# Attention over gathered lists: the destination row added to half of the gathered rows by TensorE and ScalarE

**Trace summary.** One profiled execution on the slowest core, in us unless ns is written; L12 is line 12 of the kernel. 1 busy time (PEld: TensorE's weight loads), 2 busy tenths in 40 slices (PEclk: granted clock), 3 DMA queues, 4 the chain that ended last, 5 costly groups with the idle time before them and its releaser, 6 DMA issues. The chain is left out here.

```text
span 6202.9 us, 78929 instructions
## 1 busy us (share of the span) xinstructions
PE 2063.9 (33%) x17719; PEld 1749.2 (28%) x17720; DVE 3131.3 (50%) x5322; ACT 818.4 (13%) x1147; POOL 3144.0 (51%) x3337
## 2 busy tenths in 40 slices
PE   2001122110000535666664366887577100000001
PEld 1001122110000425555553366777562000000000
DVE  9315777775534457888883344555444222222221
ACT  0201122211058101111110000000014000000000
POOL 0364765667730046555441665654100477777774
PEclk9999999999955667888885565666789555555555
DMA  9320000000059434333221232232229322222221
GB/s 411 131 28 14 6 6 5 5 5 3 3 196 325 171 75 69 74 70 68 60 50 28 48 46 43 50 48 56 115 101 398 63 47 56 55 54 48 52 48 36
DMA packets 360096, 490.94 MB, mean 79 GB/s; under 512 B 242335, under 2 KB 266144, under 8 KB 360016
## 3 DMA queue, kind: packets, MB, share of 16 engines
q0 software_dynamic: 118144, 135.58, 13.9%
q1 hardware_dynamic: 225072, 271.66, 13.0%
q10 hardware_dynamic: 16800, 82.74, 3.2%
HBM read 367.28 MB, written 122.44 MB: 79 GB/s over the span
## 5 line engine op out<-in xcount | busy, mean ns | idle before, releaser
L1724 POOL DMA_INDIRECT gathered<-TAB,gat_idx x1000 | 969.4, 969 | 317.5 <-issue 313.3
L880 POOL DMA_INDIRECT PAIR<-pair,pair_at x876 | 864.6, 987 | 395.8 <-issue 395.8
L2212 POOL DMA_INDIRECT e_rows<-FEATURES,e_idx x876 | 842.5, 962 | 275.8 <-issue 266.7
L1782 PE MATMUL banks<-at_z,ident 128*128 128x156 f32 (+1 forms) x4900 | 826.1, 348 | 246.5 <-DVEq L1918 246.5
L1782 PEld LDWEIGHTS banks<-at_z,ident 128*128 128x128 f32 x4900 | 817.1, 251 | 253.2 <-issue 253.2
L2320 DVE TENSOR_TENSOR e_z<-e_rows,e_attr 128x512 f32 x116 | 80.5, 694 | 927.3 <-DMA e_rows<-FEATURES,e_idx 859.3
L808 PE MATMUL banks<-differs,ident_b 128*128 128x32 bf16 (+6 forms) x3642 | 191.9, 221 | 805.4 <-DVEq L752 805.4
L2391 PE MATMUL banks<-ident,oxt 128*64 128x128 f32 x25 | 6.8, 417 | 1326.3 <-ACT oxt L2379 1326.3
L808 PEld LDWEIGHTS banks<-differs,ident_b 128*128 128x128 bf16 x3642 | 183.5, 119 | 811.0 <-issue 811.0
L1702 POOL DMA_INDIRECT own<-TAB,nidc x52 | 49.4, 951 | 659.8 <-DVEq L1903 400.1
L2391 PEld LDWEIGHTS banks<-ident,oxt 128*64 128x64 f32 x25 | 3.3, 157 | 1327.6 <-issue 1326.5
(11 more groups left out here) (412 smaller groups left out, 4388.1 us busy)
## 6 DMA issues: line engine op xcount, KB each, us to landing
PAIR<-fill ACTq DMA_DIRECT2D x25, 3200.0 KB, 34.7
rows<-PAIR SPq DMA_DIRECT2D x100, 800.0 KB
prow<-PAIR SPq DMA_DIRECT2D x25, 3200.0 KB
at_codes<-CODES SPq DMA_DIRECT2D x50, 768.0 KB
KEPT<-A SPq DMA_DIRECT2D x25, 800.0 KB, 14.6
A<-KEPT SPq DMA_DIRECT2D x25, 800.0 KB, 22.0
gathered<-TAB,gat_idx POOLq DMA_INDIRECT x1000
PAIR<-pair,pair_at POOLq DMA_INDIRECT x876, 2.1
```

Source lines behind the costliest of these rows:

```text
L880: pool.indirect_dma_start(g["PAIR"], at, pair[:, k, c, :], None, bounds_check=OFF - 1, oob_is_err=False).then_inc(rest_out if j else first ...
L1724: pool.indirect_dma_start(G[:, b, c, :], None, left, at).then_inc(g_in[b], 16)
L1782: mm = pe.matmul(bank(g, 4)[:, 0:wd], g["ident"][:, :], z[:, b, k, :], start=(k == 0), stop=(k == NS - 1))
L2212: pool.indirect_dma_start(G[:, k, c, :], None, table, at).then_inc(g_in[q], 16)
```

**Timings so far.**

| what | value |
|---|---|
| time, median of 3 runs | 6198.65 us (6197.7 to 6203.76) |
| the profiled execution's own time, its span | 6204.75 us, 6202.9 us |
| busy over the span: VectorE, GpSimd, TensorE, ScalarE | 50%, 51%, 33%, 13% |
| 155 us of layer 1 (2790 to 2945): busy VectorE, TensorE, GpSimd | 135.73, 102.48, 83.97 us; granted clock 0.86 |
| 155 us of layer 2 (3875 to 4030): busy VectorE, TensorE, GpSimd | 84.05, 125.70, 97.89 us; granted clock 0.61 |

**Reference program.**

```python
def _gatv2_conv(x, src, dst, Wl, bl, Wr, br, att, bias, Hh, Cc):
    s, d = _add_self_loops(src, dst)
    xl = (x @ Wl + bl).reshape(N, Hh, Cc)
    xr = (x @ Wr + br).reshape(N, Hh, Cc)
    e = jax.nn.leaky_relu(xl[s] + xr[d], NEG_SLOPE)
    logits = jnp.einsum('ehc,hc->eh', e, att)
    m = jax.ops.segment_max(logits, d, num_segments=N)
    a = jnp.exp(logits - m[d])
    denom = jax.ops.segment_sum(a, d, num_segments=N)
    a = a / (denom[d] + 1e-16)
    out = jax.ops.segment_sum(xl[s] * a[:, :, None], d, num_segments=N)
    return out.reshape(N, Hh * Cc) + bias
```

**Patch.** VectorE adds the right row to the first 12 list columns only (`LV`). For the other 12, TensorE waits for the gathers, puts the right row into a PSUM bank (three bfloat16 pieces) and adds the gathered rows by a float32 product with the identity, in 4 groups of 3 columns in layer 1 and 2 groups of 6 in layer 2; ScalarE copies each group to `at_z`. This stands in TensorE's and ScalarE's order right behind the picked columns of the same tile. VectorE releases `own_free` after its half, and `g_free` when all copies are done; the logits of the list columns come in two halves.

```diff
+LV = LB // 2
...
-    ng = LS // gw
+    ng, nl = LS // gw, (LB - LV) // gw
...
+            def own_first(out, b):
+                for third in range(3):
+                    row = own_thirds[:, b, third, :].unsqueeze(1).to_broadcast([P, gw, wd])
+                    pe.matmul(out, g["ident_b"][:, :], row, start=(third == 0), stop=False, skip_group_check=True)
+
+            def add_gathered(t, b, i):
+                pe.reg_add(gathered[b], gathered[b], list_halves(pe, g, t) * (LH * 16))
+                wait_count(pe, g_in[b], pe.snap(gathered[b], min_val=1, max_val=T * LB * 16), g["pe_turns"])
+                wait_count(pe, blank[b], i * (2 * (LB // LH - 1)) + 2 * (LB // LH - 1), g["pe_turns"])
+                for k in range(nl):
+                    wait_count(pe, z_copied, t * (ng + nl) + ng + k + 1, g["pe_turns"])
+                    out = bank(g, (b * (ng + nl) + ng + k) % ZB)[:, 0:gw * wd]
+                    own_first(out, b)
+                    rows = G[:, b, LV + k * gw:LV + (k + 1) * gw, :].rearrange("p k w -> p (k w)")
+                    pe.matmul(out, g["ident"][:, :], rows, start=False, stop=True, skip_group_check=True)\
+                        .then_inc(z_ready, 1)
...
             def tile(t, b, i, last):
                 extras(pe, prev, nx, sum_extra)
                 pe.reg_mov(prev, extra_of(pe, g, t))
                 if not last:
                     add_picked(t + 1, 1 - b)
+                    add_gathered(t + 1, 1 - b, i + b)
                 wait_count(pe, wgt_ready, t + 1, g["pe_turns"])
...
-                st.after(dve.tensor_tensor(zb[:, NZ:NS, :], Gb, free_bcast(own_p, LB, 0), ALU.add))
+                st.after(dve.tensor_tensor(zb[:, NZ:NZ + LV, :], Gb[:, 0:LV, :], free_bcast(own_p, LV, 0), ALU.add))
+                dve.sem_inc(own_free, 1)
+                logits(zb[:, NZ:NZ + LV], NZ, NZ + LV)
+                wait_count(dve, z_copied, t * (ng + nl) + ng + nl + ZB, g["v_turns"])
                 dve.sem_inc(g_free[b], 1)
-                dve.sem_inc(own_free, 1)
-                logits(zb[:, NZ:NS], NZ, NS)
+                logits(zb[:, NZ + LV:NS], NZ + LV, NS)
...
-                for k in range(ng):
-                    wait_count(act, z_ready, t * ng + k + 1, g["act_turns"])
-                    act.copy(z[:, b, k * gw:(k + 1) * gw, :].rearrange("p k w -> p (k w)"),
-                             bank(g, k % ZB)[:, 0:gw * wd]).then_inc(z_copied, 1)
+                for k in range(ng + nl):
+                    at = k * gw if k < ng else NZ + LV + (k - ng) * gw
+                    wait_count(act, z_ready, t * (ng + nl) + k + 1, g["act_turns"])
+                    act.copy(z[:, b, at:at + gw, :].rearrange("p k w -> p (k w)"),
+                             bank(g, (b * (ng + nl) + k) % ZB)[:, 0:gw * wd]).then_inc(z_copied, 1)
```

More of the change, by code:

```diff
@@ L1566, in attend @@
     gw = 3 if 6 * wd > 512 else 6
-    ng = LS // gw
-    assert LS % gw == 0 and gw * wd <= 512 and ng % ZB == 0 and NS * heads + hc + wd <= 2 * 512
+    ng, nl = LS // gw, (LB - LV) // gw
+    assert LS % gw == 0 and gw * wd <= 512 and (LB - LV) % gw == 0 and (2 * (ng + nl)) % ZB == 0 and NS * heads + hc + wd <= 2 * 512
     with ExitStack() as ctx:
@@ L1612, in attend @@
         block = ctx.enter_context(nc.Block())
-        O_STEPS, T_STEPS, E_STEPS, X_STEPS = 5, 15, 5, 13
+        O_STEPS, T_STEPS, E_STEPS, X_STEPS = 5, 18, 5, 13
         def tiles(eng, tile):
@@ L1745, in _ @@
             prev, nx = counters(pe, "pe", "pe_turns")
+            gathered = [pe.alloc_register(f"pe_gathered{b}_{s.id}") for b in range(2)]
+            for b in range(2):
+                pe.reg_mov(gathered[b], 0)
+            def own_first(out, b):
[13 more added lines that the diff above has]
+                        .then_inc(z_ready, 1)
             def add_picked(t, b):
@@ L1751, in add_picked @@
                 for k in range(ng):
[L1752 to L1756, removed]
+                    wait_count(pe, z_copied, t * (ng + nl) + k + 1, g["pe_turns"])
+                    out = bank(g, (b * (ng + nl) + k) % ZB)[:, 0:gw * wd]
+                    own_first(out, b)
                     for c in range(gw):
@@ L1772, in _ @@
             add_picked(0, 0)
+            add_gathered(0, 0, 0)
             def tile(t, b, i, last):
@@ L1891, in tile @@
                 st.mark(dve.tensor_copy(own_p, rows[:, 1, :]))
-                wait_count(dve, z_copied, t * ng + ng + ZB, g["v_turns"])
+                wait_count(dve, z_copied, t * (ng + nl) + ng + ZB, g["v_turns"])
                 st.after(dve.tensor_tensor(zb[:, LS, :], rows[:, 0, :], rows[:, 1, :], ALU.add))
```

**Outcome.** The edit hardly moved the run time (+0.48%).

The changed kernel took 6228.98 us (median of 6 runs, 6228.19 to 6236.28) against 6199.09 us before in the same session. The ratio is 1.0048, 95% interval 1.0035 to 1.006: slower by about 30 us, inside the stated range, in the forecast direction, but well under half of the +73 us forecast. The profiled execution has a span of 6226.8 us.

The account below looks back on a forecast made before the run. VectorE paced layer 1 and gathers layer 2, but TensorE's in-order wait for gathered rows before each sum would now cost time: 6199 + 20 (layer 1) + 53 (layer 2) = 6272 us, range 6195 to 6335.

Parts of the forecast that it names:

- Main cause: TensorE, in program order, waits for the next tile's gathered rows before the current tile's sum: +20 us layer 1, +53 layer 2.
- The half add: Layer 1 VectorE: half of the 4.05 us row add goes, split logits return 0.4; about 37.5 us a tile, from 39.09.
- Layer 1, +20 us forecast: VectorE's finish waits for a sum ending near 2889, wanted at 2885; on average +0.8 us on 25 tiles.
- Layer 2, +53 us forecast: Sum begins after the next tile's gathers land; 35.7 us a tile against 33.46, +2.2 us on 24 tiles.
- The loop: Layer 2, sum to next sum over two tiles: 17 + 32 of gathers + 4.5 + sum of 18 = 71.5 us.
- the gather loop: Layer 2: add waits for gathers, next gathers for the add to free own rows; 33.46 us, losing half of 1.78.
- its sum term: Layer 2 TensorE sum of 21.14 us, shortened to about 18 if it starts at the higher clock.
- counter-case: Whole sum at higher clock, half its time in layer 2; gathers and VectorE set the pace: 6137 us; chance of faster 0.15.

**Why the forecast had the direction right and the size wrong.**

**Main cause, as forecast.** The change made the kernel slower because TensorE, in program order, waits for the next tile's gathered rows before it sums the current tile, and VectorE's finish, which takes the sum out and completes the tile, waits for that sum: 251 us of such waiting against 46 before. With that wait alone taken out, and a constant added in place of the gathered rows, the changed kernel took 6144.68 us: the wait costs 84 to 88 us (by the times, or by the ratios to the kernel before in each session), and everything else about the change gains 58 (ratio 0.9907). The wait also delays the copies of the added groups: VectorE's second half of the logits stood 53 us for them in the changed kernel, and not at all with the wait taken out. Put alone into the kernel before, the wait gave 6307.87 us against 6202.56. The Trainium skill's page "PSUM — Partial Sum Buffer", section "Engine vs sequencer instructions", says that matmuls start and complete in program order. The traces agree: no sum started ahead of the add that precedes it, even where TensorE idled 12.73 us for the rows and the weights of the waiting sum had been ready for more than 10 of them.

**The half add, mis-sized by little.** The forecast was that VectorE alone would need about 37.5 us a tile in layer 1, 1.6 us under before. Without the wait a tile with 20 gathers takes 37.83 us; with it the quickest tiles of layer 1 take 37.7 us, where nothing holds VectorE up.

**Layer 1, +20 us forecast, +7.6 measured** (1028.9 against 1021.3 us from the first to the last add). The stall was there on tiles with 24 and 20 gathers (+0.8 and +1.4 us a tile), but tiles with 16 gain 1.0 us each. The forecast named the tiles with short lists as free of the wait, but its mean of +0.8 us a tile gave them no credit for the shorter add; the mean was +0.3.

**Layer 2, +53 us forecast, +24.6 measured** (891.2 against 866.6 us). This is the step that failed: "a sum of 21.14 us, shortened to about 18 if it starts at the higher clock: 71.5 us, 35.7 a tile". The loop is sum, finish, next add, next gathers, two groups, next sum, and it spans two tiles. The sums took 11.13 us on average (all but the last tile's). Put into the same loop that is 71.5 - 7 = 64.5 us for two tiles, 32.3 a tile, no longer more than the gather loop of 33.46 - 0.9. So tiles with 20 gathers went from 33.32 to 32.73 us, where +2.2 was forecast, and tiles with 24 from 39.37 to 38.65. With 16 gathers the loop has 5 us less of gathers, 59.5 us for two tiles or 29.8 a tile, against 28.39 before: 30.32 was measured. The loop fits; its sum term did not. It was also worked out for a tile with 20 gathers and put on all 24: with 24 gathers and a sum of 18 us it gives 38.3 us, no more than the gather loop there (39.37 - 0.9), and with 16 it gives 33.3, against 28.39 before. Added up list by list, a sum of 18 us would still have cost some 50 us, so that this shortcut did no harm, by luck. What is left of the loss in layer 2 is the tiles with 16 gathers (12 us) and the last ones with 12 (7 us), the tiles with extra blocks at its start (5 us over three tiles), and the end: from the last add to the last finish it takes 43.86 us instead of 34.47. Tiles with 24 and 20 gathers gain 8 us together.

**Why the sum was short.** In the profile before, the sum of layer 2 came after 5 to 12 us of idling on most tiles and took 21.14 us; in the changed kernel it follows the added products without a gap and takes 11.05 us on most tiles. One sum of each (window and its length; busy time and count of TensorE, weight loads, VectorE, ScalarE, GpSimd; granted clock; DMA share; GB/s):

```profile
3920.00:3941.00 21.00, 21.00 (x99) 21.00 (x100) 7.64 (x13) 0.00 (x0) 12.82 (x15) 0.50 0.32 50
3949.74:3960.80 11.06, 11.05 (x99) 10.91 (x97) 2.52 (x5) 0.85 (x3) 8.31 (x10) 1.00 0.16 27
```

The granted clock is 0.50 through the long sum and 1.00 through the short one, the two levels of 1.2 and 2.4 GHz, and over 155 us of layer 2 it rose from 0.61 to 0.81. With the wait put alone into the kernel before, and so no products between it and the sum, the sums averaged 20.98 us. The Trainium skill's page "TensorE: Matmul & The Clock Gate", Part 1, describes these two levels and says that recent activity decides between them; the trace agrees on the levels, with 21.14 us at 0.50 against 11.05 us at 1.00, but the 21 us of the sum's own passes did not bring the higher one. The forecast had this as its counter-case, with the whole sum at the higher clock, but tied to it that the sum would no longer hold anything up, 6137 us. The first half came true and the second did not: the sum still started too late. That 6137 us is close to the 6144.68 us without the wait is in part luck: there the sums of layer 2 were long on about half of the tiles, and it was the missing wait, not the clock, that let the gather loop and VectorE set the pace.

**Two repairs that show what else bounds it.** Giving TensorE the half that is gathered first took the finish's wait from 251 to 62 us, but branches for the second count cost VectorE about 1.9 us a tile in layer 1: 6208.02 us against 6211.0, no faster than before (ratio 0.9996). Putting the sum ahead of the gathered rows gained 30 us in layer 1 and lost 86 in layer 2, where a sum after an idle stretch takes 21.14 us and now delays the copies that VectorE needs: 6254.88 us against 6211.0.

**What to carry to other kernels.**

Work moved to an engine with idle time also carries its waits into that engine's program order: look at what stands behind it and who needs that, before counting busy time. When two loops compete, work out each for the shortest and the longest tile, not for one typical tile. And take TensorE's durations from rows that follow the same neighbour as in the new order: a gap ahead of the same instructions was worth a factor of 1.9 here.

**What the hardware showed that was not expected.**

- The 98 float32 passes of the layer 2 sum took 21.14 us at a granted clock of 0.50 or 11.05 us at 1.00 on most tiles. After 4.7 us of idling or more every sum stayed at 0.50 through 21 us of unbroken work. Right behind the added products, 24 sums took 11.05 to 11.6 us; some of them began at 0.50, and the clock rose within their first 2 us. With the same products ahead but 0.4 to 3.0 us of idling between (the wait taken out), 5 sums were short and 12 took 19 to 21 us. The layer 1 sum, with 156 columns, took 13.15 us behind the products and 15.33 us on average with the wait alone, mostly after 5 to 18 us of idling: there the clock did rise within the sum (0.81 to 0.90 over it).
- Five register branches with their additions, and one more wait, kept VectorE from its next instruction for 1.98 us, where the gap had been 0.05 to 0.14 us. The Trainium skill's page "Advanced Engine Details and Errata", section "Control Flow Timing", gives about 108 ns for a compare-and-branch; an estimate from it for five is 0.54 us, so most of the 1.98 us lies in what stands around the branches, which no run here separates.
